# In each slot, VectorE does the next row's layer norm before the feed-forward, projection and quantisation work

## What was changed

The part `ln` of VectorE's tuple moves from the last place to the place before `ffn`. Nothing else is touched: the operations, their number and all semaphores stay.

```diff
@@ block.vector
             def ln(s, slot):
                 if s.turn:
                     if slot in LN_NORM:
                         ln_norm(s.b + 1, LN_NORM.index(slot))
                     if slot in LN_STAT:
                         ln_stats(s.b + 1, LN_STAT.index(slot))
                     if slot in LN_SLOT:
                         ln_part(s.b + 1, LN_SLOT.index(slot), ps[:, 7, :])

-            steps(dve, (maximum, inverse, qkv, y_part, ffn, proj, ffn_chains, ln))
+            steps(dve, (maximum, inverse, qkv, y_part, ln, ffn, proj, ffn_chains))
```

## What the kernel has to compute

```python
x = L0_attn_x                                   # (8, 1024, 256)
x = x + attn(layernorm(x), W_in, b_in, W_out, b_out)
x = x + ffn(layernorm(x), w_gate, w_up, w_down)

# attn: rotary embedding on q and k, causal softmax
q, k, v = split_heads(x @ W_in.T + b_in)        # 16 heads of 64
att = softmax(mask(rope(q) @ rope(k).T / 8))
y = (att @ v) @ W_out.T + b_out

# ffn: I = 704
def fp4_quant_dequant(x):                       # blocks of 16 on the last axis
    scale = max(max(|xb|) / 6, 1e-12)
    return nearest_of_grid(xb / scale) * scale
h = silu(fp4(x) @ fp4(w_gate).T) * (fp4(x) @ fp4(w_up).T)
y = fp4(h) @ fp4(w_down).T
```

## Where the time went without the edit

| what | value |
| --- | --- |
| median of 3 runs | 3357.15 us (3356.49 to 3362.36) |
| profiled execution, its time | 3359.43 us |
| its span in the trace | 3357.3 us |
| TensorE (matmul) busy | 3038.2 us, 90% |
| VectorE busy | 2508.5 us, 75% |
| ScalarE busy | 1927.8 us, 57% |
| GpSimd busy | 1734.9 us, 52% |
| chain that ended last | TensorE 44%, VectorE 28%, DMA issue on SyncE 14% |

### Its profile

The page is one execution under the profiler, slowest core; times in us unless marked ns, Lnnn a source line. Parts: engine busy times, 40 slices in busy tenths (PEclk is TensorE's granted clock), DMA queues, the critical chain, the costliest instruction groups (busy, mean ns, idle before and its releaser), DMA issues.

```text
span 3357.3 us, 74259 instructions
## 1 busy us (share of the span) xinstructions
PE 3038.2 (90%) x21796; PEld 2491.1 (74%) x21796; DVE 2508.5 (75%) x5094; ACT 1927.8 (57%) x4735; POOL 1734.9 (52%) x1932
## 2 busy tenths in 40 slices
PE   4999899998999899998999989999899998999976
PEld 3777677877777777776777777777777877777765
DVE  5666778787777867778677777778767787777787
ACT  3666565655666555665665555665555655665531
POOL 4555555564555554555455464555555564555531
PEclk7999899999999999999999999999999999999987
DMA  7434443433333433333433334333343333433300
GB/s 256 107 104 110 112 110 95 103 105 99 104 91 92 127 95 99 97 94 103 120 97 87 99 97 116 100 91 100 99 109 93 104 104 103 107 94 89 83 2 13
DMA packets 218918, 336.53 MB, mean 100 GB/s; under 512 B 55552, under 2 KB 96512, under 8 KB 218496
## 3 DMA queue, kind: packets, MB, share of 16 engines
q1 hardware_dynamic: 218496, 331.58, 36.3%
HBM read 105.92 MB, written 24.12 MB: 39 GB/s over the span
## 4 chain that ended last, share of the span: by engine, by line
PE 44%; DVE 28%; SPq 14%; issue 8%; DMA 4%; ACT 2%; POOL 1%; DVEq 0%; ACTq 0%; POOLq 0%
PE ps L817 8%; PE ps L692 7%; PE ps L800 7%; PE ps L694 6%; PE ps L693 6%; DVE rot L1091 6%; DVE nmax L1125 5%; SPq L547 4%; SPq L546 4%; SPq L545 4%; PE ps L784 4%; PE ps L785 4%; DVE qtmp L1050 2%; DVE qtmp L1054 2%; DVE h L1054 1%
## 5 line engine op out<-in xcount | busy, mean ns | idle before, releaser
L1309 POOL TENSOR_SCALAR arena<-arena,rinv 128x128 f32<-128x128 f32 (+7 forms) x1024 | 798.3, 780 | 1428.9 <-DVE rinv L1133 1428.0
L949 ACT ACTIVATE arena<-ps,nmax 128x128 f32<-128x128 f32 (+7 forms) x1024 | 767.5, 750 | 683.9 <-DVE nmax L1125 676.2
L1125 DVE TENSOR_REDUCE nmax<-ps 128x1 f32<-128x128 f32 (+7 forms) x1024 | 762.8, 746 | 397.7 <-PE ps L787 380.3
L974 ACT COPY arena<-ps 128x512 f32<-128x512 f32 (+3 forms) x1536 | 694.8, 485 | 445.8 <-PE ps L800 305.7
L800 PE MATMUL ps<-identf,arena 128*128 128x128 f32 x4608 | 688.5, 277 | 10.8 <-ACT arena L974 7.1
L784 PE MATMUL ps<-kh,qs 128*128 128x384 f32 (+5 forms) x1536 | 559.5, 365 | 103.0 <-ACT arena L949 60.7
L817 PE MATMUL ps<-arena,v 128*64 128x256 f32 (+1 forms) x5120 | 556.2, 364 | 0.1
L785 PE MATMUL ps<-kl,qs 128*128 128x384 f32 (+5 forms) x1536 | 528.5, 345 | 0.0
L800 PEld LDWEIGHTS ps<-identf,arena 128*128 128x128 f32 x4608 | 501.9, 143 | 13.6 <-POOL arena L1309 8.1
L817 PEld LDWEIGHTS ps<-arena,v 128*64 128x64 f32 x5120 | 346.0, 137 | 188.9 <-issue 34.2
L784 PEld LDWEIGHTS ps<-kh,qs 128*128 128x128 f32 x1536 | 296.0, 193 | 151.5 <-issue 106.3
(11 more groups left out here) (324 smaller groups left out, 5931.4 us busy)
## 6 DMA issues: line engine op xcount, KB each, us to landing
qs<-rot SPq DMA_DIRECT2D x1024, 64.0 KB, 2.0
kh<-rot SPq DMA_DIRECT2D x1024, 64.0 KB, 2.0
kl<-rot SPq DMA_DIRECT2D x1024, 64.0 KB, 2.0
w_in<-win_split SPq DMA_DIRECT2D x63, 512.0 KB, 3.8
w_v<-wv_split SPq DMA_DIRECT2D x32, 512.0 KB, 3.5
w_out<-wout_split SPq DMA_DIRECT2D x32, 512.0 KB, 3.6
resid<-in_x SPq DMA_DIRECT2D x8, 1024.0 KB, 5.7
mid<-resid SPq DMA_DIRECT2D x28, 256.0 KB, 3.4
```

Of the source, the lines that this page charges most:

```text
L949: act.activation(prob(u, 0, w).rearrange("p (c k) -> p c k", k=chunk), src, ACT.Exp, bias=nmax[:, u % STATS:u % STATS + 1], scale=1.0, acc ...
L974: act.copy(pt_dst(u, j0, nj), ps[:, 4 + tg % 2, 0:nj * P].rearrange("p (j q) -> p j q", q=P)).then_inc(pt_ok, 1)
L1125: dve.tensor_reduce(nmax[:, u % STATS:u % STATS + 1], ps[:, b0:b0 + w // chunk, 0:chunk], axis=AX.XY, op=ALU.max, negate=True).then_inc(ma ...
L1309: pool.tensor_scalar(pr, pr, rinv[:, u % STATS:u % STATS + 1], 1.0, ALU.mult, ALU.mult).then_inc(prob_ok, 1)
```

## On the chip

The edit hardly moved the run time (+0.25%).

The changed kernel took 3364.5 us (median of 14 executions, 3358.58 to 3373.41) beside 3356.3 us for the kernel before on the same chip (14 executions, 3345.76 to 3362.36). The ratio is 1.0025, 95% interval 1.0015 to 1.0035: slower by about 8 us, in the range forecast, and about half of the 15 us that the sum had put down. A ratio here is the time over that of the kernel before, estimated from all executions, and is not exactly the quotient of the two medians. The profiled execution of the changed kernel was the second shortest of its 14, 3360.88 us with a span of 3359.0 us, so the two traces differ in the span by only 1.7 us; what the change does is read from single slots.

What follows compares the result with a forecast made beforehand. TensorE, 90% busy, was taken to set the pace, with VectorE on the path in slots 14 to 18. Keeping 2.5 us in each of six turns, 15 us, led to 3371 us, range 3358 to 3383.

Steps and rivals of the forecast that it cites:

- the range forecast: Time of the whole changed kernel: 3358 to 3383 us around 3371 us, with chance 0.79 of being slower.
- the 15 us that the sum had put down: Whole run: 2.5 us kept in each of six turns with a feed-forward chain, 15 us in total.
- VectorE would sit idle in front of the early subtractions: Slots 14 to 16: L1082 waits for ScalarE's copy, since the quantisation chain no longer fills the wait; 0.6 us in slot 16.
- VectorE's lateness at the end of slot 16, forecast at 5 us: Slot 16: after 0.6 us of new waiting the last three operations run some 4.5 us, leaving VectorE 5 us late.
- that about 2.7 us of VectorE's lateness is left at L860: Slots 17 and 18: the sine-table wait of 2.38 us takes back about half; about 2.7 us remains for L1082 and TensorE's transposes.
- the loss is kept, 2.5 us times six: Rows 1 to 6: TensorE sets the pace elsewhere, so each turn with a feed-forward chain keeps 2.5 us of loss.
- row 0: Turn without a feed-forward chain; the prediction counted no loss there, only six other turns.
- the up product behind the normalisation of slot 10 costs next to nothing: Slot 10: the up product moved behind a normalisation costs perhaps 0.3 us more.
- The way to faster that the prediction named: TensorE's waits for L1082 before L860, L692 and L700 shrink, a third of 37 us won, about 3345 us; faster 0.07.

## Afterwards

### Why the prediction had the right side and a wrong path

**The main cause is TensorE's clock, which falls to half after one joined idle stretch.** A turn is the last step of a row, where the next row's layer norm runs. In the turns of rows 1 to 6, VectorE's subtraction of slot 16 (the difference for the third pair of 128-token tiles) now runs ahead of three quantisation operations. TensorE's transposes of slot 17 (L700) wait only for it and start at once instead of after 1.1 us. TensorE then reaches the next wait, in slot 18 for the fourth subtraction, sooner, and that one comes when it came before (the transposes L860 behind it start 40.17 us after slot 8 of the step, before 40.10). Two pauses became one: 4.07 us instead of 1.08 and 2.81 in row 6. After it the granted clock was at its lower level, 1.2 instead of 2.4 GHz, for most of slots 18 and 19, and these took 13.7 to 14.1 us in five turns of six, where the kernel before took 10.4 to 10.7 in five. Eight matmuls of no use in that pause kept the clock up in all six turns and brought the time to 0.9996 of the kernel before (the changed kernel: 1.0025); the same eight in the kernel before gave 1.0005. With the slot-16 subtraction alone moved the time was 1.0028 of the kernel before, and with that one alone put back in the changed kernel it was 0.9990. What is shown is that the loss hangs on this one move and goes away when the pause is filled; why a given pause is followed by a fall of the clock and another is not stays open (see the last section).

The Trainium skill ("TensorE: Matmul & The Clock Gate", in "Part 1: The HAM clock gate" and its part "What's actually happening") says that the array's clock is gated at two levels by how busy TensorE has lately been, the low one being the default. The traces agree: L860's four transposes took 1.11 us after 4.07 us of idleness and 0.65 us after 2.81 us.

**Right: VectorE would sit idle in front of the early subtractions.** The rounded copy by ScalarE that they need stands behind the exponential of the same slot. Forecast were new waits of about 1.9, 2.1 and 0.6 us in slots 14 to 16; row 6 has 2.22 (0.38 of it old), 1.69 and 0.55, over the run 33.6 us instead of 9.6.

**Mis-sized: VectorE's lateness at the end of slot 16, forecast at 5 us.** It was 2.1 us in row 6: the wait for the sine table began 35.3 us after slot 8 before and 37.5 after. Of new idle time there were 4.1 us, close to the 4.6 forecast; but the operations of the quantisation chain, once shifted, were shorter. L1050 fell from 1.33 to 0.53 us, L1055 from 1.85 to 0.89, L1047 from 0.58 to 0.19: 2.2 us less work. Before, L1050 (2772.48 to 2773.81) and L1055 (2777.31 to 2779.16) overlapped GpSimd's normalisation and bias sum (2771.83 to 2773.43 and 2776.50 to 2778.41); after, L1050 at 2775.23 ran with GpSimd idle. The rows are, first of the kernel before, then of the kernel after:

```profile
2771.83 1.60 POOL L1309 TENSOR_SCALAR arena<-arena,rinv 128x1024 f32<-128x1024 f32 x1 [1.70 <-DVE rinv L1133]
2772.48 1.33 DVE L1050 TENSOR_SCALAR qtmp<-h 128x704 int32<-128x704 int32 x1
...
2775.23 0.53 DVE L1050 TENSOR_SCALAR qtmp<-h 128x704 int32<-128x704 int32 x1
```

In the whole trace of the kernel before, all 6 executions of L1050 on 704 columns with GpSimd idle took 0.53 us, and 56 of the 60 that overlapped a GpSimd operation took 1.33 to 1.34. A chain must not be moved at the durations that it has in its old place. The Trainium skill ("SBUF — State Buffer", section "SBUF: two separate sides") has VectorE and GpSimd share one pair of ports as an exclusive lock. The trace agrees for these operations, which ended 0.38 us (L1050) and 0.75 us (L1055) after the GpSimd operation beside them; no run here isolates it.

**Wrong, and the step that failed: that about 2.7 us of VectorE's lateness is left at L860** (TensorE's transposes of the hidden tile, in slot 18). The fourth subtraction stands behind a rotary operation (L1091) that waits for the sine table, whose load is issued only after a queue of placement DMAs on SyncE (L545 to L547, copies of the rotated queries and keys). The chain of waits that led to L860 in the kernel before ran through that queue, in row 6 (start, us, what):

```profile
2778.57 0.59 SPq L546
2779.20 0.59 SPq L547
2779.97 0.45 SPq L521
2780.45 2.74 DMA sin_t<-in_sin
2783.33 0.14 DVE rot L1091
...
2784.74 0.61 DVE xT L1082
...
2785.47 0.65 PE ps L860 x4
```

VectorE's 2.38 us of waiting for that table was slack. The prediction did use it: it took about 2.3 us off a lateness of 5 us, which left 2.7. The step failed because the lateness that went into it was more than twice too large: the measured 2.1 us fitted into the slack whole. Over the run this wait shrank from 15.6 us in six turns to 2.7 in four, and L860 did not move (0.07 us on average). The slack is now nearly used up: with the eight matmuls added to the changed kernel, row 6's chain comes through VectorE's own work instead of the table. What the prediction did not have at all is TensorE's clock; that the measured 8 us fell into the stated range is luck, for they came by another way than the 15 us of the sum.

**Wrong: the loss is kept, 2.5 us times six.** No delay of L860 was there to keep; what was lost came behind it, by the clock. Slots 18 and 19 together are 16 us longer over the six turns (82 us instead of 66), but slot 18 starts 0.8 us sooner in most of them, since slot 17 waits less: at slot 20 a turn is 1.90 us late on average. At slot 26 it is 1.11 us late. What is given back in between is again the clock: before, it fell for 3.4 us around slots 24 and 25 in four turns of six, after in one; a turn without that fall is 1.5 us shorter there (11.3 us from slot 22 to slot 26 instead of 12.8). Six times 1.11 is 6.7 us, against 8.2 us between the medians. Why the clock stays up at slot 24 in these turns no run here settles.

**Put at nothing: row 0.** The prediction left it out, as it has no feed-forward chain there. Its turn got 1.9 us shorter (102.7 us instead of 104.6). In all four kernels with the statistics and the normalisation early it took 101.6 to 102.7 us, in all four with them late 104.6 to 104.9. In the two traces the seven turns together thus lose 4.8 us; the spans differ by 1.7 us and the medians by 8.2, and single turns of the changed kernel begin from 2.3 us earlier to 3.3 us later than before, so one trace of each does not settle the rest.

**Right: the up product behind the normalisation of slot 10 costs next to nothing.** TensorE waits 2.6 us for it in slot 11 (15.4 us in six turns), and is back on its old time by slot 14, because in slot 13 it had waited anyway (in row 6 1.34 us for an exponential, 0.40 and 0.48 us for two others). With the statistics and the normalisation alone moved the time was 0.9992 of the kernel before (0.9981 to 1.0004). In the turn of row 2 of the changed kernel the clock did fall for 3.4 us after this wait, and slot 14 came 1.2 us late.

The way to faster that the prediction named, shorter waits for the subtraction on TensorE, did happen at slot 17 (6.5 us of waiting gone) and is what brought on the loss.

### What to carry to other kernels

When a wait of the engine that sets the pace is removed while the next wait on the same path stays, nothing is won: the idle time is joined, and on TensorE a joined pause can cost the clock. Before moving work, follow the chain of waits back from the instruction that ends the second pause; here it led to a DMA queue, so that VectorE's order could neither speed it up nor, within 2.4 us, slow it down. Where a pause cannot be removed, keeping it split or filling it with matmuls into a bank that is about to be overwritten can help; here both took the loss away, though the split pause was still followed by a short fall in three turns of six.

### What the runs showed that was not expected

- A pause of 4.07 us before L860 was followed by half the clock and a pause of 2.81 us was not; of six pauses of 2.81 to 3.21 us in the kernel before, one (3.16 us) was. Length alone does not decide it: pauses of 3 us before L700 were followed by a short fall in three turns of six, the pause of 2.6 us in slot 11 by one in 5 of 24 turns (four kernels), and with only the statistics and the normalisation early a pause of 3.53 us before L860 (row 4) by none. That the rest hangs on where a pause falls in time is a guess that no run tests.
- One long fall of the clock costs about 2.4 us here: in row 6 the time from L860 to slot 20 was 8.8 us with it and 6.4 us with the pause filled and the clock full. (Slots 18 and 19 took 13.9 and 11.0 us, but 0.6 us of that is L860, which started 40.3 and 39.7 us after slot 8.)
- The same VectorE operation on 128x704 elements took 1.33 us beside a GpSimd operation and 0.53 us with GpSimd idle.
- In slots 24 and 25 a fall of the clock for 3.4 us is in four of six turns of the kernel before, and in none of the five turns of the changed kernel that had the long fall six slots earlier; the turn with the short fall (row 2) had both.
- The statistics and the normalisation ahead of the weights' quantisation made the turn of row 0 about 2 us shorter, a gain of the change that its loss in the other turns hid.
